# Two attention stages: the order in which SyncE sends shift rows, v and stacks, and a stack in 14 transfers instead of 22

**Trace summary.** The page is one execution under the profiler, slowest core; times in us unless marked ns, Lnnn a source line. Parts: engine busy times, 40 slices in busy tenths (PEclk is TensorE's granted clock), DMA queues, the critical chain, the costliest instruction groups (busy, mean ns, idle before and its releaser), DMA issues. The chain is left out here.

```text
span 2383.0 us, 32224 instructions
## 1 busy us (share of the span) xinstructions
PE 2071.4 (87%) x12048; PEld 1210.1 (51%) x12048; DVE 1453.1 (61%) x2484; ACT 1164.4 (49%) x2431; POOL 135.2 (6%) x171
## 2 busy tenths in 40 slices
PE   7977999999999998699999957788888888898685
PEld 5763333333333336588888846443444444445564
DVE  5317999999999956544334154565555555553667
ACT  3212787877787872232222122265555555563143
POOL 0000000000000001100000000000000000000202
PEclk9996999999999999799999979587777787786888
DMA  5455242242423103420010034211110102101411
GB/s 211 164 149 65 33 59 37 42 54 32 61 35 46 24 2 106 151 86 20 16 36 1 18 117 152 55 38 32 33 37 24 46 24 46 24 3 55 154 53 71
DMA packets 101036, 143.61 MB, mean 60 GB/s; under 512 B 32100, under 2 KB 43236, under 8 KB 100864
## 3 DMA queue, kind: packets, MB, share of 16 engines
q1 hardware_dynamic: 99664, 139.37, 23.5%
q10 hardware_dynamic: 832, 1.41, 0.4%
q0 software_dynamic: 384, 0.77, 0.1%
HBM read 93.91 MB, written 47.05 MB: 59 GB/s over the span
## 5 line engine op out<-in xcount | busy, mean ns | idle before, releaser
L755 DVE TENSOR_REDUCE maxesB<-s_psB 128x1 f32<-128x1024 f32 x512 | 602.9, 1219 | 92.6 <-PE s_psB L782 82.1
L720 ACT ACTIVATE probsB<-st_psB 128x512 f32<-128x512 f32 x1024 | 528.8, 602 | 130.4 <-PE st_psB L793 130.1
L752 DVE CUSTOM_DVE_ANT_0 junkG<-s_psG,ramp 128x896 bf16<-128x896 f32 (+7 forms) x512 | 366.2, 755 | 283.1 <-PE s_psG L782 281.5
L720 ACT ACTIVATE probsG<-st_psG 128x512 f32<-128x512 f32 (+3 forms) x768 | 335.7, 494 | 248.8 <-PE st_psG L793 130.5
L782 PE MATMUL s_psB<-k_stackB,q_stackB 48*128 48x512 f32 x1024 | 409.6, 480 | 26.4 <-DMA k_stackB<-k_parts 17.4
L793 PE MATMUL st_psB<-q_stackB,k_stackB 50*128 50x512 f32 x1024 | 376.4, 451 | 32.9 <-ACT probsB L720 5.6
L782 PE MATMUL s_psG<-k_stackG,q_stackG 52*128 52x512 f32 (+3 forms) x768 | 287.5, 488 | 103.3 <-DMA q_stackG<-mpartsG 63.5
L793 PE MATMUL st_psG<-q_stackG,k_stackG 54*128 54x512 f32 (+3 forms) x768 | 317.7, 501 | 6.8 <-ACT probsG L720 3.2
L782 PEld LDWEIGHTS s_psB<-k_stackB,q_stackB 48*128 48x128 f32 x1024 | 173.4, 190 | 242.0 <-DVE maxesB L755 167.7
L826 PE MATMUL o_psB<-probsB,v_onesB 128*32 128x512 f32 x2048 | 273.6, 606 | 0.0
L782 PEld LDWEIGHTS s_psG<-k_stackG,q_stackG 52*128 52x128 f32 x768 | 152.9, 239 | 189.5 <-DMA q_stackG<-mpartsG 71.6
(11 more groups left out here) (240 smaller groups left out, 2837.4 us busy)
## 6 DMA issues: line engine op xcount, KB each, us to landing
q_stackB<-q_parts SPq DMA_DIRECT2D x186, 64.0 KB
k_stackB<-k_parts SPq DMA_DIRECT2D x93, 128.0 KB
q_stackG<-q_parts SPq DMA_DIRECT2D x186, 64.0 KB
q_parts<-partsA SPq DMA_DIRECT2D x16, 512.0 KB, 2.8
k_parts<-partsA SPq DMA_DIRECT2D x16, 512.0 KB, 2.8
q_parts<-partsF SPq DMA_DIRECT2D x16, 512.0 KB, 2.8
k_stackG<-k_parts SPq DMA_DIRECT2D x93, 64.0 KB
xA<-in_x SPq DMA_DIRECT2D x4, 1024.0 KB
```

The source lines that it names most:

```text
L720: act.activation(probs[:, (i % ring) * GH + h, first:HALF], st_ps[:, n % n_st, first:HALF], ACT.Exp).then_inc(st_used, 1)
L752: dve.tensor_tensor_reduce(junk[:, n % JUNK, 0:width], scores, ramp[:, SEQ - width:SEQ], 1.0, LOWEST, ALU.add, ALU.max, out).then_inc(maxe ...
L755: dve.reduce_max(out, scores, AX.X).then_inc(maxed, 1)
```

**Old kernel.**

- time, median of 3 runs: 2378.68 us (2375.28 to 2379.78)
- the profiled execution: 2384.77 us, span 2383.0 us
- PE, PEld busy: 2071.4 us (87%), 1210.1 us (51%)
- DVE, ACT, POOL busy: 1453.1 us (61%), 1164.4 us (49%), 135.2 us (6%)
- mean granted TensorE clock: 0.886
- stage B (full attention): about 177 to 955 us
- stage G (causal attention): about 1495 to 2165 us
- sends of q, k to the stacks by SyncE: 186 of 64 KB and 93 of 128 KB in B; 186 of 64 KB, 93 of 64 KB and 62 of 16 KB (bias) in G

**Computes.**

```python
# layer 0: full attention, keys and values of its own for each head
scores = jnp.einsum('bhqd,bhkd->bhqk', q, k) / jnp.sqrt(jnp.float32(D_K))
attn = jax.nn.softmax(scores, axis=-1)
out = jnp.einsum('bhqk,bhkd->bhqd', attn, v)
...
# layer 1: causal, one key and value head for all 32, a linear bias by head
scores = jnp.einsum('bqhd,bkd->bhqk', q, k) * scale
scores = jnp.where(causal[None, None], scores + alibi[None], NEG_INF)
probs = jax.nn.softmax(scores, axis=-1)
attn = jnp.einsum('bhqk,bkd->bqhd', probs, v).reshape(B, S, H)
...
x = x + _layernorm(_L0_attn_ref(_layernorm(x, axis=-1), ...), axis=-1)
x = x + _layernorm(_L0_ffn_ref(_layernorm(x, axis=-1), ...), axis=-1)
x = x + _layernorm(_L1_attn_ref(_layernorm(x, axis=-1), ...), axis=-1)
x = x + _layernorm(_L1_ffn_ref(_layernorm(x, axis=-1), ...), axis=-1)
```

**Modification.** The two transfers of a q part (one for each half of the queries) become one with both halves, and so do the two of the bias rows: per side 6 instead of 9 transfers in B, 7 instead of 11 in G. In SyncE's loop v of iteration it+1 and the shift rows of turn 2it+1 now go ahead of the stack of iteration it+2. The bytes stay the same.

```diff
--- before.py
+++ after.py
@@ -619,7 +619,7 @@
     where = {take: n for n, take in enumerate(takes)}
     exps_of = [[where["exp", i, h] for h in range(GH)] for i in range(len(steps))]
 
-    n_loads = 16 * SIDES * (3 * len(Q_PARTS) + (2 if causal else 0))
+    n_loads = 16 * SIDES * (2 * len(Q_PARTS) + (1 if causal else 0))
     n_rows = 16 * SHIFT * SIDES
 
     with nc.Block() as block:
@@ -628,13 +628,11 @@
             for u in sides:
                 for r, (a, b) in enumerate(zip(Q_PARTS, K_PARTS)):
                     dst = slice(SIDE * u + HD * r, SIDE * u + HD * r + HD)
-                    for half in range(2):
-                        engine.dma_start(qst[dst, buf, half, :, :].bitcast(F32), qparts(a, it, u, half)).then_inc(stacks, 16)
+                    engine.dma_start(qst[dst, buf, :, :, :].bitcast(F32), qparts(a, it, u)).then_inc(stacks, 16)
                     engine.dma_start(kst[dst, buf, :, :].bitcast(F32), kparts(b, it, u)).then_inc(stacks, 16)
                 if causal:
-                    for half in range(2):
-                        engine.dma_start(qst[SIDE * u + MAIN:SIDE * u + top, buf, half, :, :].bitcast(F32),
-                                         bias_q(it, u, half)).then_inc(stacks, 16)
+                    engine.dma_start(qst[SIDE * u + MAIN:SIDE * u + top, buf, :, :, :].bitcast(F32),
+                                     bias_q(it, u)).then_inc(stacks, 16)
 
         @block.sync
         def _(sp):
@@ -658,15 +656,15 @@
             load_stacks(sp, 1)
             for it in range(ITS):
                 max_rows(2 * it)
+                if it < ITS - 1:
+                    sp.wait_ge(v_set, it + 2)
+                    load_v(it + 1)
+                max_rows(2 * it + 1)
                 if it:
                     sp.wait_ge(st_made, max(exps_of[first_of[2 * it] - 1]) + 1)
                 if it < ITS - 2:
                     sp.wait_ge(stacks, n_loads * (it + 2))
                     load_stacks(sp, it + 2)
-                if it < ITS - 1:
-                    sp.wait_ge(v_set, it + 2)
-                    load_v(it + 1)
-                max_rows(2 * it + 1)
             sp.wait_ge(m_rows, n_rows * TURNS)
 
         @block.gpsimd
@@ -1459,9 +1457,9 @@
                         return oT[:, it, half, :]
                     return oT[:, bass.ds(it, 1), half, :].rearrange("p a t -> p (a t)")
 
-                def heads_q(c, it, u, half):
-                    v = q_parts[layer].rearrange("c i (u j d) (f t) -> c i u f d j t", u=SIDES, d=HD, f=2)
-                    return v[c, one(it), u, half].rearrange("i d j t -> (i d) j t")
+                def heads_q(c, it, u):
+                    v = q_parts[layer].rearrange("c i (u j d) (f t) -> c i u d f j t", u=SIDES, d=HD, f=2)
+                    return v[c, it, u]
 
                 def heads_k(c, it, u):
                     if layer:
@@ -1472,8 +1470,8 @@
                 def v_of(it):
                     return v_rows[layer][one(it // NG if layer else it)].rearrange("i p k c -> (i p) k c")
 
-                def bias_q(it, u, half):
-                    return bias_copy[one(it % NG), u, :, half].rearrange("i r (j t) -> (i r) j t", j=GS)
+                def bias_q(it, u):
+                    return bias_copy[it % NG, u].rearrange("r f (j t) -> r f j t", j=GS)
 
                 ctx, sb, ps, sems = phase()
                 with ctx:
```

**After the run.** Change in run time: -2.7%.

The changed kernel takes 2319.05 us (2315.58 to 2320.51, 4 runs) against 2379.23 us before (2375.28 to 2386.78, 4 runs): 60 us less, ratio 0.9727, 95% interval 0.9697 to 0.9758. (The ratios here are worked out over the runs and are not the quotients of the two medians, which would be 0.9747.) The forecast was 2238 us with 2205 to 2325 as its range: the measured time lies inside the range, near its slow end, but 60 us came where 141 were forecast.

What follows compares the result with a forecast made beforehand. It took the causal stage to be held by TensorE's waits for shift rows and the 1.2 GHz clock behind them: 2378.7 - 51 (waits) - 93 (clock) = about 2235 us. It predicted 2238 us, range 2205 to 2325.

Steps and rivals of the forecast that it cites:

- the wait and what ends it: Causal stage: with rows and v sent first, TensorE waits 1.0 us instead of 4.4, over 15 iterations 51 us.
- the cause is the order: Causal stage: SyncE sends a later stack before the shift rows; sending rows and v first gives 3.4 us in each iteration.
- a wait of 1 us mostly no longer drops the clock: Causal stage: of about 110 us that the clock could give back, 85% was counted, 93 us.
- The price of the lower level: Causal stage: time at 1.2 GHz costs 1 - 2.86/4.47 = 0.36 of itself, from steps of four heads at both clocks.
- enough room: Causal stage: VectorE and ScalarE, busy 368 and 364 us of 670, leave room for the clock's gain.
- The merge: Stack transfers: merging only shortens the send, off the path once the stack goes last; no gain of its own counted.
- The rival named for a slower time: Both stages: stacks sent last land late, 1 to 2 us in each of 28 iterations, about 2395 us; slower 0.03.
- The forecast's other branch: Causal stage: if the remaining wait still drops the clock, only the 51 us come, about 2328 us; no chance given.

**Why the prediction was right about the wait and wrong about the clock.**

**Right: the wait and what ends it.** The forecast said that in the causal stage TensorE waits at turn 2it+1, the second half of each iteration, only because SyncE is still sending a later iteration's stack when the shift rows are ready, and that sending rows first leaves 1.0 us of 4.4. Measured: 0.92 to 1.05 us at 13 of the 16 turns (0.56, 1.65 and 2.68 us at the others), and in total 64.6 us of waits for the rows became 22.1 us, 42.5 us less. The first row now goes out 0.03 us behind the parts of the maximum at all 16 turns, where it was 1.6 to 4.6 us behind them at 13 of the 16. The forecast had 51 us for this term; it took 3.4 us off each of 15 waits, while one of them, 5 us at turn 0, is the first of the stage and did not change, and the last two before, behind which no stack is sent any more, were only 0.7 and 1.1 us.

**Right: the cause is the order.** With the new order alone and 22 transfers as before the kernel took 2326.8 us against 2381.68 us, ratio 0.9749 (0.9693 to 0.9806), and its waits for the rows were 22.1 us in all, those of the whole change. With the merged transfers alone it took 2377.01 us, ratio 0.9971 (0.9949 to 0.9994). This is the main cause of the 60 us: shift rows no longer stand behind a stack that nobody needs for an iteration. What the merge adds on top of the new order, if anything, the runs do not tell: the runs of the new order alone lie from 2307.8 to 2333.2 us.

**Wrong: "a wait of 1 us mostly no longer drops the clock".** The forecast counted 93 us for the clock on that step. The granted clock still fell from 1.00 to 0.50 behind each of the 16 turns. What came back is the difference between the 68.3 us by which the causal stage got shorter and the 42.5 us of waits, 26 us, from low stretches that are shorter by 99 us together. The price of the lower level was right: with TensorE made not to wait for the rows at all, the same iteration took 30.3 us with the clock held and 34.1 us with 10 us at the lower level, 0.37 us for each us at 1.2 GHz, where the forecast had 0.36. In part that is luck, since the two steps that it compared do not hold the same matmuls. (Of the low time 26 us before and 5 us after lay under the waits for rows themselves, where the level costs nothing; the other 78 us at that price are 29 us.) The missed term is how many microseconds at 1.2 GHz go away, 99 of 338 instead of some 260.

**What showed it.** When one spare matmul filled the remaining 0.9 us at each such turn, with nothing starting earlier, the kernel took 2276.4 us, 43 us less than the changed kernel, and the time at 1.2 GHz in the stage fell from 239 to 125 us. So a turn with a bit under 1 us of idleness, which the forecast supposed mostly harmless, still left 43 us to be had. How much of them comes from the idleness gone and how much from the work added is not shown. The Trainium skill, "TensorE: Matmul & The Clock Gate", section "A second HAM failure mode: psum-queue depth-cycling", says of another kernel that TensorE's small idle spells between groups of matmuls made the clock go back and forth between its two levels; this trace agrees, with mostly 0.93 us of idleness at the turn and gaps of 0.25 and 0.3 to 0.5 us behind it.

**Wrong by omission: the wait was not the only idleness.** When TensorE did not wait for the rows at all in 13 turns, the clock still fell behind 10 of them, and the kernel took 2281.0 us, 38 us less than the changed kernel, some 14 of them the waits themselves. In those turns TensorE still stood 0.25 us for ScalarE and 0.53 us for VectorE in the first steps of the new half. The forecast took VectorE's and ScalarE's 368 and 364 busy us of 670 for enough room; by average it is, but not in the first two steps of a turn. Why the clock held behind the first 3 of the 13 turns and fell behind the other 10, with the same gaps, is not settled. That these gaps are what lowers it there is argued and not shown: no run takes them away.

**The merge.** The forecast put it off the path once the stack goes last, and the kernel with the new order alone agrees within its interval. That the DMA engines are busier with the merged transfers (share 0.67 against 0.44 while a stack is sent), and that rows sent behind them land 0.8 us later, was not foreseen; whether the one causes the other was not tested. It does not show in the changed kernel's waits, since the rows go ahead.

**The rival named for a slower time**, stacks that land too late when sent last, did not appear: no wait of TensorE for a later stack is in the profile, only the first load of each stage. Its price of about 2395 us does not follow from its own terms: 1 to 2 us in each of 28 iterations are 28 to 56 us, so about 2407 to 2435 us with the gain at the rows eaten, or 2356 to 2384 us with the 51 us kept.

**What would have told.** The forecast's other branch, that only the 51 us come if the remaining wait still drops the clock, about 2328 us, was 9 us from the 2319 us measured. The trace of the kernel before held that case: in the last two iterations of the causal stage no stack is sent, and the waits at their turns were 0.69 and 1.13 us. The first matmuls behind these waits in the kernel before, and windows of 2 us around them (PEclk is the third number from the end):

```profile
2102.39 0.49 PE L782 MATMUL s_psG<-k_stackG,q_stackG 52*128 52x512 f32 x1 [0.69 <-DMA q_stackG<-mpartsG]
...
2137.57 0.73 PE L793 MATMUL st_psG<-q_stackG,k_stackG 54*128 54x512 f32 x3 [1.13 <-DMA q_stackG<-mpartsG]
```
```profile
2102.00:2104.00 2.00, 1.35 (x7) 0.67 (x7) 1.08 (x3) 1.04 (x3) 0.00 (x0) 1.00 0.00 0
2104.00:2106.00 2.00, 1.47 (x16) 0.98 (x16) 1.89 (x7) 2.00 (x6) 0.00 (x0) 0.84 0.00 0
...
2139.00:2141.00 2.00, 2.00 (x12) 0.93 (x11) 0.00 (x0) 2.00 (x6) 0.00 (x0) 0.63 0.00 0
2141.00:2143.00 2.00, 1.81 (x10) 0.48 (x9) 0.00 (x0) 1.62 (x4) 0.00 (x0) 0.50 0.00 0
```

TensorE started again at 2102.39 and at 2137.57, and the clock fell behind both. These two turns had the short wait that the change gives all of them (the second, the last of the stage, has no row scores beside its key scores and so is less alike), and they pointed to the branch at 2328 us. That branch came 9 us near without the right terms: it had 51 us of waits and nothing of the clock, and 42.5 and 26 us came in the stage.

**What to carry to other kernels.**

On a queue that sends in program order, put what an engine waits for now ahead of what is needed an iteration later; only the way of the rows themselves is then left, 3.9 us from first send to use here, and about 3 us of it lay under other work. Count a shorter wait as its own microseconds, and the clock as a second term that need not come back with it: look in the trace for a place that already has the short wait, and read the clock behind it. Where the wait can't go, a matmul of no use in it can pay (try it; why it pays is not fully shown here): 43 us here for about 1 us of work in each of 16 turns.

**What the runs showed of the hardware.**

- The granted clock fell from 2.4 to 1.2 GHz at all 16 turns, 13 of them with 0.9 to 1.05 us of idleness of TensorE, though TensorE was busy 2.1 to 2.5 of every 2.5 us in the steps ahead of them; at 15 of them it fell 1.1 to 3.3 us after work had begun again, and it came back mostly after 7 to 17 us. With a matmul of about 1 us in the wait's place it fell at 6 of the 16; with no wait and no such matmul, at 10 of 13.
- With the same instructions and the same gaps an iteration took 30.3 us or 34.1 us, by whether the clock fell; the same kernel did both.
- Two transfers of 64 KB made into one of 128 KB, with the same runs of 2 KB, are sent in 0.56 us instead of 0.89 us. But each send of a k part between them, itself unchanged, takes 0.58 us instead of 0.42, the DMA engines are shown busier for the same bytes (share 0.67 against 0.44 at 117 and 116 GB/s while a stack is sent), and the rows sent behind them landed 0.8 us later (medians 4.66 and 3.88 us from first send to use). The cause of this was not looked for.
